# A joint root for three groups, and passes that begin in the drain of the last: a four-layer graph network on one Trainium2 core

## The chip, the cores and the metric

The kernel is one program on one core of a Trainium2 chip. The core has a matrix engine (TensorE, PE in the profile), a vector engine (VectorE, DVE), an activation engine (ScalarE, ACT), a general engine (GpSimd, POOL) and a synchronizing engine (SyncE, SP) that issues most DMAs. Each engine works through its own list of instructions in order; they meet in semaphores only. The metric is device time in microseconds for one execution, the median of several runs.

## What is computed

The input is x, 100000 nodes of 128 float32 features, and 25000 edges sorted by receiver. Four graph layers follow each other, each inside a residual connection and a normalization without weights:

```python
x = _layernorm(x + _L0_gnn_ref(x, src, dst, W, gamma, beta))   # relu(segment_sum(h[src]) @ W.T) + h, normalized
x = _layernorm(x + _L1_gnn_ref(x, W, attn_w, src, dst))        # attention over the edges of a receiver
x = _layernorm(x + _L2_gnn_ref(x, src, dst, ...))              # hn @ W_self + mean of hn[src] @ W_neigh + b
x = _layernorm(x + _L3_gnn_ref(x, edge_index, edge_type_9, ...))   # messages into a gated recurrent cell, nodes below 50000 are set, as written
```

Nodes that receive no message need no edge at all. For them the kernel computes all four layers densely, group by group; the rows of receiving nodes are computed again in "slot" passes, one slot for an edge.

## The kernel before

**Groups and rings.** A group is 1024 rows, 8 on each of 128 partitions (W = 8), 512 KB. 98 groups hold the nodes (ND), 25 groups the edge slots. Most buffers are rings of four (R = 4), some of two; group g uses r = g % 4. The large ones are slices of one SBUF tensor BUF: X_ (loaded rows), O_ and OW (rows to store), A_, A2_, A3_, M_ (masks, and two of the four xn).

**Phases and semaphores.** A Phase counts each stage of a pass on a semaphore: done(name, g) is what to wait for until stage name of group g is over, moved(name, g, r) the same for a DMA, old(g, n) says that a ring slot was used before. finish(engine, pass) waits until every stage and every DMA of a pass is over. unrolled(steps, stages) writes an engine's list: at step i it emits, in the order of the list, stage body for group i - offset. So each engine's order of work is written by hand, as pairs of offset and stage.

**AB** is the opening pass over all 98 groups. A group is loaded (X_), DVE takes its statistics (bn1, ag1), ACT the root (sq1), DVE reciprocal and shift (rc1, nm1: 1 / sd and -mean / sd), ACT applies them (xn), POOL multiplies by gamma (gm, L568), PE adds bias, x and xn in PSUM (y0), DVE takes statistics again (bn2, ag2), ACT three roots (roots, L1504 to L1506, as the second, third normalizations of a node without messages follow from one variance), DVE inverse (L843), shift (L855), factors (L850, fd), ACT applies (hn, L1515). store12 writes the row and two factors, 520 KB. PE turns the rows (trW), ACT evicts (ev, L1461), PE multiplies by the self weights (yw), DVE adds (third, x3, L865), takes statistics (bn3, ag3), ACT root (sq3), DVE r3 and nm2, ACT applies (x3, L1522; done name apa), and store3 writes 512 KB. bn is L735, ag L744, reciprocals of 8 columns L751, nm L757, roots of 8 columns L1433. ACT's order in a step is ev(g-5), hn(g-4), xn(g-1), x3(g-8), roots(g-3), sq3(g-6), sq1(g); DVE's is in the diff.

POOL has a second job in AB: 600 indirect DMAs, in batches of four, one or two batches behind each multiply (source rows, L577; home slots written, L587, and read back, L598). SP's step is load g, store12 of g-4, store3 of g-8; a load waits for xn and y of g-4.

**Behind AB** come L0 (slots of the first layer; POOL gathers the receivers' rows, L630, ring "own"; masks by SP), C1, L1, C2, L2, C3, L3. L0, L1, L2, L3 are slot passes; C1, C2, C3 run the gated cell of the last layer over a third of the dense groups each (33, 32, 33 steps), PE-turned (tr), evicted (ev, L1461), gated, with Newton steps on DVE in place of a root (L905 to L917). Beside C1, C2, C3 POOL gathers rows for the next slot pass (G1, G2, G3, L538), started by finish of the pass before. Between C1 and L1 lies a chain of small work on the edge sequence. Every engine calls finish for a pass before it begins the next, and SP too, so the first load of a pass is issued when the last store of the pass before has landed:

```python
                dense(f"C{k}", load, store, 7)
                finish(sp, f"C{k}")
...
            slot_phase("L0", None, (), same_d, 6, tab12)
            last_layer(1)
```

## Time and profile before

| | us |
|---|---|
| three runs, median (lowest to highest) | 3509.79 (3506.35 to 3512.66) |
| the profiled execution | 3505.65 |
| its span, first to last instruction | 3503.8 |
| busy in the span: DVE, PE, ACT, POOL | 2971.6, 2586.6, 2572.7, 1859.3 |
| AB, from the first statistics to the last nm on DVE | 78 to 1208 |
| L0; C1; small chain | 1218 to 1531; 1532 to 1842; 1842 to 1948 |
| L1; C2; L2 | 1951 to 2151; 2151 to 2450; 2450 to 2740 |
| C3; L3 | 2740 to 3050; 3051 to 3504 |

In the rows further down, a group's row has source line, engine, operation, output and input, shapes, count, then busy time and mean ns of one, then idle time of the engine just before them and what ended it. A timeline row has start, length, engine, line, operation and count; in brackets stands the idle time before it and who ended it. Instructions of one engine overlap at their ends, so what one costs is read from start to start. Busy is no proof of need: an instruction that is held up while it runs counts as busy.

### The profile page before, as it was taken

The page shows a single profiled execution, that of the slowest core. Times are in us where ns is not written, and L with a number is a line of the kernel's source. Part 1 is how long each engine was busy: PE and PEld are TensorE (multiplying, and loading weights), DVE is VectorE, ACT ScalarE, POOL GpSimd, SP SyncE. Part 2 cuts the span into 40 slices and gives each one's busy share as a digit, 9 for nine tenths or more (in the row PEclk, how much of TensorE's full clock was granted, in tenths as well). Part 3 has the DMA queues.
Part 4 walks back from the last instruction along what each step waited for, and adds up shares of the span by engine and source line. Part 5 has one row for each costly group of instructions (what it writes and reads, how often), then busy time and mean ns, then how long its engine had stood idle before and what let it go on. Part 6 is the DMA issues. An engine that isn't in the chain of part 4 may idle for free. (4 is left out here: it accounts for less than half of the span.)

```text
span 3503.8 us, 50706 instructions
## 1 busy us (share of the span) xinstructions
PE 2586.6 (74%) x10375; PEld 1496.5 (43%) x10375; DVE 2971.6 (85%) x13052; ACT 2572.7 (73%) x6495; POOL 1859.3 (53%) x1714
## 2 busy tenths in 40 slices
PE   0778888888887677768860466885777788599995
PEld 0345444444444444434430454443666444344442
DVE  4799999999999789959989796998999599677775
ACT  0799999999999857768880244887999588645453
POOL 0877777777777477747740003775000577324444
PEclk7898898988889888889985677998788899799998
DMA  1455554444434334435540894565444355423331
GB/s 44 138 175 170 179 149 140 137 143 140 143 137 146 140 112 145 133 99 169 173 137 16 253 289 155 170 174 145 137 147 143 118 168 175 129 76 103 103 102 54
DMA packets 230395, 490.89 MB, mean 140 GB/s; under 512 B 54642, under 2 KB 113138, under 8 KB 230086
## 3 DMA queue, kind: packets, MB, share of 16 engines
q1 hardware_dynamic: 178886, 410.12, 34.9%
q0 software_dynamic: 51200, 77.54, 9.9%
q14 instruction: 223, 1.83, 0.2%
q8 instruction: 86, 1.41, 0.2%
HBM read 277.95 MB, written 211.32 MB: 140 GB/s over the span
## 5 line engine op out<-in xcount | busy, mean ns | idle before, releaser
L538 POOL DMA_INDIRECT S<-t,homei x600 | 637.9, 1063 | 888.2 <-issue 880.9
L1173 PE MATMUL PS<-BUF,whT 128*128 128x512 f32 x1476 | 694.0, 602 | 3.6 <-ACT BUF L1461 3.6
L735 DVE BATCH_NORM_STATS2 st<-BUF 128x6 f32<-128x128 f32 x2952 | 603.5, 277 | 8.0 <-DMA BUF<-in_x_dram 4.1
L1188 PE MATMUL PS<-ident,BUF 128*128 128x128 f32 x2952 | 425.9, 290 | 235.3 <-DMA BUF<-t 75.4
L1188 PEld LDWEIGHTS PS<-ident,BUF 128*128 128x128 f32 x2952 | 356.7, 150 | 396.6 <-issue 268.3
L1173 PE MATMUL PS<-BUF,ident 128*128 128x512 f32 x984 | 522.4, 656 | 0.0
L1469 ACT ACTIVATE BUF<-BUF,nm,rs 128x128 f32<-128x128 f32 x1184 | 476.5, 527 | 21.4 <-DVE nm L757 21.4
L1173 PE MATMUL PS<-bias,ones 3*128 3x512 bf16 x492 | 210.2, 427 | 369.6 <-DVE BUF L865 189.3
L1575 ACT ACTIVATE BUF<-BUF,nm,rs 128x128 f32<-128x128 f32 x984 | 392.1, 479 | 40.6 <-DVE nm L911 40.1
L1173 PE MATMUL PS<-wsc,BUF 128*128 128x128 f32 x1968 | 398.2, 346 | 0.0
L744 DVE BATCH_NORM_AGGREGATE mv<-st 128x2 f32<-128x6 f32 x4536 | 357.6, 151 | 22.2 <-issue 0.2
L1173 PEld LDWEIGHTS PS<-BUF,whT 128*128 128x128 f32 x1476 | 260.3, 192 | 233.9 <-issue 226.8
L1173 PEld LDWEIGHTS PS<-wsc,BUF 128*128 128x128 f32 x1968 | 328.8, 243 | 73.4 <-issue 73.4
L552 POOL DMA_INDIRECT out_dram<-BUF,sci x200 | 196.9, 984 | 279.7 <-ACT BUF L1575 139.8
L568 POOL TENSOR_TENSOR BUF<-BUF,gam_b 128x1024 f32<-128x1024 f32 x98 | 230.9, 2356 | 199.1 <-ACT BUF L1469 198.3
L1522 ACT ACTIVATE BUF<-BUF,nm,rs 128x128 f32<-128x128 f32 x784 | 314.9, 522 | 0.0
L735 DVE BATCH_NORM_STATS2 st<-PS 128x6 f32<-128x128 f32 x1384 | 288.9, 283 | 26.1 <-PE PS L1173 23.3
L1173 PEld LDWEIGHTS PS<-bias,ones 3*128 3x128 bf16 x492 | 45.3, 92 | 602.9 <-issue 577.8
L1515 ACT ACTIVATE BUF<-PS,nm,rsq 128x128 f32<-128x128 f32 x784 | 283.5, 479 | 0.6 <-DVE nm L855 0.5
L1461 ACT ACTIVATE BUF<-PS 128x1024 f32<-128x1024 f32 (+1 forms) x271 | 254.8, 940 | 37.6 <-PE PS L1188 37.6
L1545 ACT ACTIVATE BUF<-BUF,col 128x1024 f32<-128x1024 f32 (+1 forms) x148 | 148.6, 1004 | 175.2 <-DVE BUF L951 100.9
L1447 ACT ACTIVATE BUF<-PS,nm,rs 128x128 f32<-128x128 f32 x600 | 217.9, 490 | 77.4 <-DVE nm L757 77.4
(217 smaller groups left out, 4618.6 us busy)
## 6 DMA issues: line engine op xcount, KB each, us to landing
t<-BUF SPq DMA_DIRECT2D x147, 520.0 KB
BUF<-t SPq DMA_DIRECT2D x147, 512.0 KB
t<-BUF SPq DMA_DIRECT2D x122, 512.0 KB, 2.9
BUF<-in_x_dram SPq DMA_DIRECT2D x97, 512.0 KB
out_dram<-BUF SPq DMA_DIRECT2D x97, 512.0 KB
BUF<-keep_d SPq DMA_DIRECT2D x50, 512.0 KB, 5.7
BUF<-same_d SPq DMA_DIRECT2D x25, 512.0 KB, 5.8
BUF<-take_d SPq DMA_DIRECT2D x25, 512.0 KB, 5.7
```

Of the source, the lines that this page charges most:

```text
L538: g_.indirect_dma_start(out=S[:, t, 0:width], out_offset=None, in_=table[:, :], in_offset=bass.IndirectOffsetOnAxis(ap=index[:, t:t + 1], ...
L568: g_.tensor_tensor(row, row, gam_b[:, :].unsqueeze(1).to_broadcast([P, W, D]), ALU.mult)\
L735: ins = v.bn_stats(stats[:, j, :], src_[:, j, :])
L744: ins = v.bn_aggr(mv[:, r, j, :], stats[:, j, :])
L1173: return te.matmul(o, a, b, start=start, stop=stop)
L1188: ins = te.transpose(o[:, j, :], source[:, j, :], ident[:, :])
L1447: ins = s.activation((rows or (lambda r: ring(O_, r, n)))(r)[:, j, :], source(r)[:, j, :], ACT.Identity, bias=nm2[:, r, j:j + 1], scale=rs ...
L1461: s.activation(dest(r), source, ACT.Copy).then_inc(st[name], 1)
L1469: ins = s.activation(dest[:, j, :], source[:, j, :], ACT.Identity, bias=nm1[:, r, j:j + 1], scale=rs1[:, r, j:j + 1])
L1515: ins = s.activation(wrow(r)[:, j, :], wide(2 * (r % 2))[:, j, :], ACT.Identity, bias=nm3[:, r, j:j + 1], scale=rsq[:, r, 2, j:j + 1])
L1522: ins = s.activation(ring(A3_, r)[:, j, :], ring(A3_, r)[:, j, :], ACT.Identity, bias=nm2[:, r, j:j + 1], scale=rs2[:, r, j:j + 1])
L1575: ins = s.activation(Y(r)[:, j, :], Y(r)[:, j, :], ACT.Identity, bias=nm2[:, r, j:j + 1], scale=rs2[:, r, j:j + 1])
```

## The change

The change has two parts, and an order of SP that goes with them.

1. **Joint root in AB.** The three normalizations that DVE and ACT work on in one step belong to groups i (first), i - 3 (second) and i - 6 (third). Their variances go to one buffer, mvj. arguments(i) forms five arguments in three DVE operations (the three of the second group by two products), one ACT root of 40 columns takes them all (sqj), one reciprocal of 40 columns follows (inverse, at i + 1), and two operations make the shifts (shift for the second, shifts for first and third). DVE's and ACT's orders in a step are new. The pass has six more steps for the joint stages. SP's step is load g, store12 of g-7, store3 of g-9.
2. **Passes that begin in the drain.** unrolled takes a third number, steps more or fewer. The first four loads of C1, C2, L2, C3 and L3 are emitted on SP between the last stores of the pass before (first_four), each with waits for what used its buffer last. The finish calls of DVE, PE and ACT at a pass's end go; a wait for the whole of the last pass stands at the first y (DVE), the first gates or transposes (PE), or the first apply (ACT). L0's four masks are issued behind AB's last store, and POOL gathers the first four groups of L0's receiver rows as soon as their slots are free. L1 loads its weights (lda) and masks before its rows. The turned ranks move to bank 7 and are copied to sS before C2.

The core of the diff:

```diff
 def unrolled(steps, stages):
 
-    lag = max(o for o, _ in stages)
+    stages = [(o, body, (more + [0])[0]) for o, body, *more in stages]
+    lag = max(o + more for o, _, more in stages)
     for i in range(steps + lag):
-        for o, body in stages:
-            if 0 <= i - o < steps:
+        for o, body, more in stages:
+            if 0 <= i - o < steps + more:
                 body(i - o, (i - o) % R)
...
+    MID, LATE = 3, 6
...
+        ph["AB"] = phase(ND, "bn1 ag1 xn gm y bn2 ag2 fd hn tr ev yw x3 bn3 ag3 apa", "ldx sto st2")
+        ph["ABJ"] = phase(ND + LATE, "arg:3 sqj rcj nmj shj", "")
...
             q = ph["AB"]
...
-            unrolled(q.steps, [(0, load), (4, store12), (8, store3)])
-            finish(sp, "AB")
+            unrolled(q.steps, [(0, load), (7, store12), (9, store3)])
+            qa = ph["AB"]
+            for r in range(R):
+                if r < 2:
+                    sp.wait_ge(*qa.moved("st2", last_in(qa, r + 2), r + 2))
+                    hold()
+                else:
+                    sp.wait_ge(*qa.done("y", last_in(qa, r)))
+                    hold()
+                sp.dma_start(flat(ring(M_, r)), spread(same_d, r, W)).then_inc(rg["ldm"][r], 16)
+
+            def slot_phase(name, table, freed_x, keep, lag, dest, take=None, rows=lambda r: OW[:, r], early=False, ahead=()):
...
                     if take is not None:
...
                         sp.dma_start(flat(ring(A_, r % 2)), spread(take, g, W)).then_inc(rg["lda"][r], 16)
+                    if table is not None and take is None:
+                        load_x(q, g, r, tiles(slots(table), g, W)[:, :, 0:D], freed_x, prior=ph["C2"], was=("y",))
                     if q.old(g):
...
+                    elif early:
+                        sp.wait_ge(*ph["C2"].done("w", ph["C2"].steps - 1))
...
                     sp.dma_start(flat(ring(M_, r)), spread(keep, g, W)).then_inc(rg["ldm"][r], 16)
+                    if take is not None:
+                        load_x(q, g, r, tiles(slots(table), g, W)[:, :, 0:D], freed_x)
...
+                def later(g, r):
+                    load(g + R, r)
+                return load, [(R, later, -R) if early else (0, load), (lag, store)] + list(ahead)
...
+                    load_x(q, g, r, nodes(tab3, g + g0), ("y",), prior=ph[AHEAD[f"C{k}"]], was=freed)
...
+            def first_four(q, body, late):
+
+                return (q.steps + late, body, R - q.steps)
...
+            def load3(g, r):
+                if q3.old(g):
+                    sp.wait_ge(*q3.done("y", g - R))
+                    hold()
+                else:
+                    sp.wait_ge(*ph["C3"].done("y", ph["C3"].steps - 1))
+                    hold()
+                sp.dma_start(ring(X_, r, 4), tiles(slots(tab3), g, 4)).then_inc(rg["ldx"][r], 16)
...
+            load_c1, c1 = last_layer(1, ("y", "rel"))
+            _, l0 = slot_phase("L0", None, (), same_d, 6, tab12, early=True, ahead=[first_four(ph["L0"], load_c1, 3)])
+            load_l2, l2 = slot_phase("L2", tab12, ("ya", "u"), keep2_d, 6, tab3, rows=lambda r: ring(O_, r), early=True)
+            load_c2, c2 = last_layer(2, ("ya",), [first_four(ph["C2"], load_l2, 3)])
+            _, l1 = slot_phase("L1", tab12, ("ya",), keep1_d, 4, tab12, take1_d, ahead=[first_four(ph["L1"], load_c2, 1)])
+            load_c3, c3 = last_layer(3, ("ya", "u"), [first_four(ph["C3"], load3, 3)])
+            l2 = l2 + [first_four(ph["L2"], load_c3, 3)]
+
+            unrolled(ph["L0"].steps, l0)
+            unrolled(ph["C1"].steps, c1)
+            finish(sp, "C1")
...
+            unrolled(ph["L1"].steps, l1)
+            unrolled(ph["C2"].steps, c2)
+            unrolled(ph["L2"].steps, l2)
+            unrolled(ph["C3"].steps, c3)
...
-            finish(pool, "AB")
...
+                else:
+                    pool.wait_ge(*qa.done("xn", last_in(qa, r)))
+                    hold()
+                    pool.wait_ge(*qa.done("y", last_in(qa, r)))
                     hold()
...
                 def relu(g, r):
+                    if g == 0:
+                        finish(dve, "AB")
+                        step(v.memset(ones, 1.0), "one0")
...
+            def arguments(i, k):
+                for g, name in ((i, "ag1"), (i - MID, "ag2"), (i - LATE, "ag3")):
+                    if 0 <= g < ND:
+                        dve.wait_ge(*q.done(name, g))
+                v.tensor_scalar(arg[:, k, 0:3, :], mvj[:, k, :, :, 1], EPS, None, ALU.add).then_inc(st["arg"], 1)
+                dve.wait_ge(*qj.done("arg", i, 1))
+                hold()
+                v.scalar_tensor_tensor(arg[:, k, 3, :], arg[:, k, 1, :], EPS, mvj[:, k, 1, :, 1], ALU.mult, ALU.add)\
+                    .then_inc(st["arg"], 1)
+                dve.wait_ge(*qj.done("arg", i, 2))
+                hold()
+                v.scalar_tensor_tensor(arg[:, k, 4, :], arg[:, k, 3, :], EPS, mvj[:, k, 1, :, 1], ALU.mult, ALU.add)\
+                    .then_inc(st["arg"], 1)
+
+            def inverse(i, k):
+                dve.wait_ge(*qj.done("sqj", i))
+                v.reciprocal(rsj[:, k], sdj[:, k]).then_inc(st["rcj"], 1)
+
+            def shift(i, k):
+                dve.wait_ge(*qj.done("rcj", i))
+                v.scalar_tensor_tensor(nmj[:, k, 1, :], mvj[:, k, 1, :, 0], -1.0, rsj[:, k, 4, :], ALU.mult, ALU.mult)\
+                    .then_inc(st["shj"], 1)
+
+            def shifts(i, k):
+                dve.wait_ge(*qj.done("rcj", i))
+                v.scalar_tensor_tensor(nmj[:, k, 0:3:2, :], mvj[:, k, 0:3:2, :, 0], -1.0, rsj[:, k, 0:3:2, :], ALU.mult, ALU.mult)\
+                    .then_inc(st["nmj"], 1)
+
+            def joint_ag(name, after, stats, kind, late):
+                def f(g, r):
+                    dve.wait_ge(*q.done(after, g))
+                    hold()
+                    for j in range(W):
+                        ins = v.bn_aggr(mvj[:, (g + late) % R, kind, j, :], stats[:, j, :])
+                    ins.then_inc(st[name], 1)
+                return f
...
+                k = (g + MID) % R
+                dve.wait_ge(*qj.done("rcj", g + MID))
...
+                v.tensor_tensor(OW[:, r, :, D:DF].rearrange("p t k -> p k t"), rsj[:, k, 1:4:2, :],
+                                sdj[:, k, 4:5, :].to_broadcast([P, 2, W]), ALU.mult).then_inc(st["fd"], 1)
...
             unrolled(q.steps, [
-                (4, inverse),
-                (4, shift),
-                (6, third),
-                (1, rc_stage(q, "rc1", "sq1", sd1, rs1)),
-                (4, factors),
-                (1, nm_stage(q, "nm1", "rc1", mv1, rs1, nm1)),
+                (1, inverse, LATE),
                 (6, bn_stage(q, "bn3", st3, O3, lambda g, r: q.done("x3", g))),
+                (1, shift, LATE),
+                (1, shifts, LATE),
+                (0, bn_stage(q, "bn1", st1, lambda r: ring(X_, r), lambda g, r: q.moved("ldx", g, r))),
                 (3, bn_stage(q, "bn2", st2, lambda r: wide(2 * (r % 2)), lambda g, r: q.done("y", g))),
-                (3, ag_stage(q, "ag2", "bn2", st2, mv2)),
-                (7, rc_stage(q, "r3", "sq3", sd2, rs2)),
-                (6, ag_stage(q, "ag3", "bn3", st3, mv3)),
-                (0, bn_stage(q, "bn1", st1, lambda r: ring(X_, r), lambda g, r: q.moved("ldx", g, r))),
-                (7, nm_stage(q, "nm2", "r3", mv3, rs2, nm2)),
-                (0, ag_stage(q, "ag1", "bn1", st1, mv1))])
-            finish(dve, "AB")
-
-            finish(dve, "G0")
+                (6, joint_ag("ag3", "bn3", st3, 2, LATE)),
+                (0, joint_ag("ag1", "bn1", st1, 0, 0)),
+                (3, joint_ag("ag2", "bn2", st2, 1, MID)),
+                (5, factors),
+                (0, arguments, LATE),
+                (5, third)])
             ones = OW[:, :, :, D:DF]
-            step(v.memset(ones, 1.0), "one0")
             layer0()
...
+                    if g == 0:
+                        finish(dve, AHEAD[name])
...
+            dve.wait_ge(*PEQ.at("rdeg"))
+            step(v.tensor_copy(sS[:, :], PS[:, 7, 0:T]), "rdeg")
...
+                    if g == 0 and name == "C1":
+                        finish(pe, "L0", ("sto", "sdp", "sdr"))
+                    if g == 0 and name == "C2":
+                        pe.wait_ge(*ph["L1"].done("wt", ph["L1"].steps - 1))
...
+                    if g == 0 and prior is not None:
+                        prior()
...
             def xn(g, r):
-                act.wait_ge(*q.done("nm1", g))
+                act.wait_ge(*qj.done("nmj", g))
...
-            def roots(g, r):
-                act.wait_ge(*q.done("ag2", g))
-                vv = mv2[:, r, :, 1]
-                s.activation(sdq[:, r, 0, :], vv, ACT.Sqrt, bias=epsc[:, :]).then_inc(st["sq2"], 1)
-                s.activation(sdq[:, r, 1, :], vv, ACT.Sqrt, bias=epsc2[:, :], scale=1.0 + EPS).then_inc(st["sq2"], 1)
-                s.activation(sdq[:, r, 2, :], vv, ACT.Sqrt, bias=epsc3[:, :], scale=1.0 + EPS + EPS * EPS)\
-                    .then_inc(st["sq2"], 1)
+                for j in range(W):
+                    ins = s.activation(xn_ring(r)[:, j, :], ring(X_, r)[:, j, :], ACT.Identity, bias=nmj[:, r, 0, j:j + 1],
+                                       scale=rsj[:, r, 0, j:j + 1])
+                ins.then_inc(st["xn"], 1)
+
+            def roots(i, k):
+                act.wait_ge(*qj.done("arg", i))
+                s.activation(sdj[:, k], arg[:, k], ACT.Sqrt, bias=zeroc[:, 0:1]).then_inc(st["sqj"], 1)
...
-                act.wait_ge(*q.done("nm3", g))
...
+                k = (g + MID) % R
                 for j in range(W):
...
             unrolled(q.steps, [
-                (5, copy(q, "ev", "tr", lambda r: ring(A2_, r % 2), wide(4), "yw", 2)),
                 (4, hn),
                 (1, xn),
-                (8, x3),
-                (3, roots),
-                (6, root(q, "sq3", "ag3", sd2, var(mv3))),
-                (0, root(q, "sq1", "ag1", sd1, var(mv1)))])
-            finish(act, "AB")
-            act.wait_ge(*V.at("one0"))
+                (0, roots, LATE),
+                (7, x3),
+                (4, copy(q, "ev", "tr", lambda r: ring(A2_, r % 2), wide(4), "yw", 2))])
...
+                emptied = copy(q, "ev", "tr", lambda r: XT(r), wide(0), "ot", R)
+                def evict(g, r):
+                    if g == 0 and AHEAD[name] != "L2":
+                        act.wait_ge(rg["sto"][3], ph[AHEAD[name]].end[("sto", 3)])
+                    emptied(g, r)
+                (4, apply_stage(q, ybank(2), prior=lambda: finish(act, "C2"))),
+            for r in (2, 3):
+                act.wait_ge(rg["sto"][r], ph["C3"].end[("sto", r)])
```

## Rows read from the trace of the kernel before

**Rows 1.** The page's head and its part 1, for the whole span.

```profile
span 3503.8 us, 50706 instructions
...
PE 2586.6 (74%) x10375; PEld 1496.5 (43%) x10375; DVE 2971.6 (85%) x13052; ACT 2572.7 (73%) x6495; POOL 1859.3 (53%) x1714
```

**Rows 2.** Instructions that read the tile gam_b, POOL's, over the whole span.

```profile
L568 POOL TENSOR_TENSOR BUF<-BUF,gam_b x98: 2338/2355/2385, 86.2 to 1172.8; 128x1024 f32<-128x1024 f32 x98
```

**Rows 3.** Busy time by stretches, the middle of AB.

```profile
190.00:1173.00 983.00, 806.08 (x3130) 466.66 (x3128) 937.74 (x5474) 941.66 (x2607) 717.26 (x620) 0.89 0.45 150
```

**Rows 4.** Timeline of ACT, one pass of AB.

```profile
599.88 2.89 ACT L1515 ACTIVATE BUF<-PS,nm,rsq 128x128 f32<-128x128 f32 x8
...
605.69 3.20 ACT L1522 ACTIVATE BUF<-BUF,nm,rs 128x128 f32<-128x128 f32 x8
608.77 0.32 ACT L1504 ACTIVATE sdq<-mv,epsc 128x8 f32<-128x8 f32 x1
...
609.72 1.03 ACT L1461 ACTIVATE BUF<-PS 128x1024 f32<-128x1024 f32 x1
610.62 1.86 ACT L1515 ACTIVATE BUF<-PS,nm,rsq 128x128 f32<-128x128 f32 x5
```

**Rows 5.** Timeline of DVE, the same pass of AB.

```profile
601.23 0.20 DVE L751 RECIPROCAL rs<-sd 128x8 f32<-128x8 f32 x1
...
607.59 0.78 DVE L757 SCALAR_TENSOR_TENSOR nm<-mv,rs 128x8 f32<-128x8 f32 x1
...
609.50 0.30 DVE L843 RECIPROCAL rsq<-sdq 128x24 f32<-128x24 f32 x1 [0.57 <-ACT sdq L1506]
...
610.04 2.15 DVE L865 SCALAR_TENSOR_TENSOR BUF<-BUF,PS 128x128 f32<-128x128 f32 x8
```

**Rows 6.** Timeline of DVE, the next pass of AB.

```profile
612.11 0.19 DVE L751 RECIPROCAL rs<-sd 128x8 f32<-128x8 f32 x1
...
618.48 2.47 DVE L757 SCALAR_TENSOR_TENSOR nm<-mv,rs 128x8 f32<-128x8 f32 x1
```

**Rows 7.** Timeline of POOL, the gamma multiplies of both passes.

```profile
606.00 2.35 POOL L568 TENSOR_TENSOR BUF<-BUF,gam_b 128x1024 f32<-128x1024 f32 x1 [2.80 <-ACT BUF L1469]
...
618.55 2.37 POOL L568 TENSOR_TENSOR BUF<-BUF,gam_b 128x1024 f32<-128x1024 f32 x1
```

**Rows 8.** Timeline of ACT, the last of five roots in the next pass.

```profile
621.53 0.30 ACT L1433 ACTIVATE sd<-mv,epsc 128x8 f32<-128x8 f32 x1 [1.09 <-DVE mv L744]
```

**Rows 9.** Groups by line and form, DVE from 300 to 1100 us.

```profile
L757 DVE SCALAR_TENSOR_TENSOR nm<-mv,rs 128x8 f32<-128x8 f32 x142 | 118.3, 833 | 0.0
```

**Rows 10.** Groups by line and form, POOL from 300 to 1100 us.

```profile
L568 POOL TENSOR_TENSOR BUF<-BUF,gam_b 128x1024 f32<-128x1024 f32 x71 | 167.3, 2356 | 95.6 <-ACT BUF L1469 95.1
```

**Rows 11.** Timeline of ACT, its first work of C1, C2, L2, C3, L3.

```profile
1538.82 1.02 ACT L1461 ACTIVATE BUF<-PS 128x1024 f32<-128x1024 f32 x1 [7.33 <-PE PS L1188]
...
2156.72 1.02 ACT L1461 ACTIVATE BUF<-PS 128x1024 f32<-128x1024 f32 x1 [8.51 <-PE PS L1188]
...
2456.31 1.28 ACT L1433 ACT_TABLE_LOAD   x1 [10.03 <-DMA BUF<-t]
...
2746.34 1.02 ACT L1461 ACTIVATE BUF<-PS 128x1024 f32<-128x1024 f32 x1 [9.50 <-PE PS L1188]
...
3055.18 0.60 ACT L1461 ACTIVATE BUF<-PS 128x512 f32<-128x512 f32 x1 [8.44 <-PE PS L1188]
```

**Rows 12.** Timeline of DVE, its first scan and second relu of L0.

```profile
1221.44 2.29 DVE L792 TENSOR_TENSOR_SCAN BUF<-BUF,PS 128x1024 f32<-128x1024 f32 x1 [3.42 <-DMA BUF<-same_d]
...
1240.62 1.23 DVE L806 SCALAR_TENSOR_TENSOR BUF<-PS,BUF 128x1024 f32<-128x1024 f32 x1 [4.52 <-DMA BUF<-in_x_dram,dgi]
```

**Rows 13.** Timeline of DVE, two steps of a Newton chain in C1.

```profile
1577.57 0.17 DVE L913 TENSOR_TENSOR nwt<-rs 128x16 f32<-128x16 f32 x1
1577.85 0.17 DVE L915 SCALAR_TENSOR_TENSOR nwt<-nwt 128x16 f32<-128x16 f32 x1
```

**Rows 14.** Timeline of DVE, the last ya of L2.

```profile
2729.33 1.23 DVE L767 TENSOR_TENSOR PS<-PS,BUF 128x1024 f32<-128x1024 f32 x1 [3.21 <-PE PS L1173]
```

154 lines of the change are left out of this document (64 added, 90 removed).

## The prediction, made before the changed kernel was built or run

> **What bounds the kernel now.** I read the page first, then the busy time by stretches, then single passes of the opening loop in the timelines of ACT, DVE and POOL, and last what the engines waited for where one pass ends and the next begins. The profiled execution took 3505.65 us, 1.85 more than its span [rows 1]; the median of the three runs is 4.1 us above it, so sums are made against 3505.65 and 4.1 is added at the end. No engine is busy for the whole span (DVE 85%, PE 74%, ACT 73%), so the span has to be read stage by stage.
>
> The opening pass, AB, is the largest stage. Its 98 gamma multiplies on POOL start from 86.2 to 1172.8 [rows 2]. Between 190 and 1173 us, 87 groups long, DVE is busy 937.7 of 983 us and ACT 941.7 [rows 3]: 11.3 us a group, with two engines at 95%. One pass of ACT shows why [rows 4]: hn at 599.88, xn done before 605.69, x3 there, the five roots from 608.77, the eviction at 609.72, the next hn at 610.62. That is 10.74 us with nothing idle. The pass of DVE beside it runs from 601.23 to 612.11 [rows 5, 6], 10.88 us; in it DVE waited 0.57 us for a root, and the nm of L757 took 0.78 us where others take 0.17, so its own work is 9.70 us. In the next pass that nm takes 2.47 us, from 618.48 on [rows 6]; POOL's multiply of 2.37 us starts at 618.55 [rows 7]. The nm holds up ag1 behind it, and ACT's root waits 1.09 us for that [rows 8]. Over 142 such nm the mean is 833 ns [rows 9], 0.66 us over 0.17 each, 1.33 us a group. So AB is ACT at 10.75 us, plus some 0.55 us that DVE's stall behind POOL's multiply passes on to it. POOL is close behind: in 800 us and 71 groups the multiply waited 95.1 us for xn [rows 10], so POOL needs (800 - 95.1) / 71 = 9.93 us a group.
>
> The passes behind it (L0, C1, L1, C2, L2, C3, L3) begin after a full stop: last result, store, landing, then loads, landing, first transposes. ACT shows five of these stops: 7.33, 8.51, 10.03, 9.50 and 8.44 us of idle [rows 11]. Entering L0, DVE waits 3.42 us for the mask and then, among others, 4.52 us for gathered rows [rows 12].
>
> **Part 1, the joint root.** ACT loses five small activations a group, from 608.77 to 609.72, 0.95 us [rows 4]. It gains one of 40 columns: one of 8 takes 0.19 us start to start (five in 0.95), the eviction of 1024 columns 0.90, so 32 more columns cost (0.90 - 0.19) / 1016 x 32 = 0.02: 0.21 us. ACT's pass becomes 10.74 - 0.95 + 0.21 = 10.0 us. DVE loses three reciprocals and three nm: 0.54 us from 609.50 to 610.04 for the wide pair [rows 5], and 0.09 for each of the four others, 0.9 in all. It gains one reciprocal of 40 columns (8 take 0.20 us, 24 take 0.30 [rows 5], so 0.40), two nm (0.2), and three small operations for the root's arguments, of which the second and third each wait for the one before. Newton's steps are such a chain, 0.28 us apart [rows 13]; with a wait for ag2 ahead of them I take 0.77. What falls away is ag2's wait close behind bn2, some 0.25. DVE's own work becomes 9.70 - 0.9 + 1.37 - 0.25 = 9.9 us. The arguments, which the trace doesn't show, cost 0.3 us at least (0.1 each without gaps) and 1.1 at most (each waits 0.36).
>
> The loop now goes from DVE (arguments of step i) to ACT (root i) and back (inverse i) once a step. Let ACT's hn start at A. xn ends at A + 5.8 [rows 4], the root follows, inverse can start at A + 6.2, shift stands 2.0 us behind it (inverse, bn3) at A + 8.2, and the next hn is due at A + 10.0: 1.8 us of slack. On DVE the arguments are ready some 7.7 us after inverse, where the root takes them at 8.0, and third (2.07 us) covers the round trip. The hand-over is hidden while DVE's pass stays under 10.4 us or so.
>
> What becomes of the stall decides the size. POOL's multiply starts 0.2 us behind xn when POOL is idle, and later when eight indirect DMAs stand before it: 12.55 us from one multiply to the next [rows 7], some 5 less with four. On time it lies beside third, inverse and bn3, none of which pairs two SBUF tensors; only such pairs are seen stretched. Late by 12.5 - 10.4 = 2.1 us, in every second group, it reaches the shift and holds it for 0.3 to 2.2 us. Two passes of ACT then take 20.8 us. I take **10.4 us a group**; the lower end is 10.1 (ACT 10.0, POOL 9.93), the upper 10.8. (11.3 - 10.4) x 87 = 78 us, between 43 and 104. The first ten groups run at POOL's pace and give nothing. The drain is a step of x3 shorter: 3 us. Part 1: **81 us**.
>
> The Trainium skill, GPSIMD Engine Reference, Specifications, says that the SBUF interfaces of GpSimd are shared with VectorE and contended by VectorE's instructions with two SBUF inputs. The trace agrees for nm. By this rule two argument operations, shift, shifts and factors are all exposed, one more than before; its worst outcome is rival B.
>
> **Part 2, SyncE's stores at 7 and 9.** store12(g) moves from behind load g+4 to behind load g+7, store3(g) from g+8 to g+9. The rows stored by store12(g) are written again by hn(g+4), two steps of 10 us after the y that load g+7 waits for; third(g+4) wants its rows 9 us after store3(g) is issued. Both are hidden: 0 us. If that cover were gone, hn would wait for a landing; the nearest row is the mask's 3.42 us [rows 12]. fd now comes at step 5, so a store at 4 would have held the next load; at 7 it doesn't.
>
> **Part 3, passes that begin in the drain.** The next pass's first loads now stand between the last stores on SyncE, behind waits for y, ya, u or rel of the last groups. What is late next, for each stop of [rows 11], in order:
> - L0 to C1: the first transposes wait for the last apply and lie beside ACT's last dots. The whole 7.3.
> - L1 to C2: PE has the length of ACT's last apply for DVE's copy of the ranks and eight transposes. 8.4 of 8.51.
> - C2 to L2: DVE starts at once, but its first ag1 takes about as long as ACT's last applies. 9 of 10.03.
> - L2 to C3: loads wait for ya of the last group, done at 2730.56 [rows 14], 6.3 us before ACT is free at 2736.84; a load lands in some 4. 9.4 of 9.50.
> - C3 to L3: ACT must see two stores of C3 landed. 7.7 of 8.44.
>
> These make 41.8 us. In L1 the load that is needed first is issued first: 1.5. AB to L0: the masks are issued behind the last store, not behind its landing (3 us of the 3.42), and receiver rows of four groups are gathered in the drain, so the waits of the first relu's for POOL's gathers go; the row shows the largest, 4.52 [rows 12], and four smaller ones make it 9.5. Part 3: **56 us**, between 30 (half of each stop comes back as a wait for a load) and 64 (no stop at all). POOL's rounds of table gathers are no new bound: each begins with the landed stores of a pass and is over before the pass beside it ends, and C2 and C3 begin only some 8 us earlier against them.
>
> **Sum.** 3505.65 - 81 - 56 = 3368.7; plus 4.1: **3373 us**.
>
> **Rivals.**
> A. DVE, not ACT, bounds AB, and its stall stays at 1.33 us: 9.9 + 1.33 = 11.2 us a group. AB gives 9 + 3 us; 3510 - 68 = 3442. For it: DVE's share is as high as ACT's [rows 3]. Against it: the operations that can stall now stand elsewhere against xn.
> B. Slower. The multiply meets the arguments or the shift in every group, 2.37 us [rows 7]. DVE's pass is 12.3 us, and 87 x 1.0 us are lost against 56 won: 3510 + 31 = 3541. It decides from a mean stall of 2.0 us a group on (9.9 + 2.0 = 11.3 + 56 / 87). For it: POOL is late in every second group. Against it: the arguments lie 4 us ahead of the multiply's start.
> C. The stops don't go: loads come early, but apply, landing or table load is late next and half remains: 3373 + 26 = 3399.
> D. The joint root ties three groups to the slowest, 10.8 us a group: 3373 + 35 = 3408.
>
> **Chances.** Forecast (10.1 to 10.6 us a group, stops mostly gone: 3348 to 3392) 0.58; C or D 0.22; A 0.13; B 0.07. The range leaves out A and B: 3345 to 3420. A measurement of this kernel can tell 0.2%, 7 us, from no change. Faster 0.92, same 0.02 (part of B), slower 0.06.
>
> **What would show it.** ACT's pass in AB at 10.0 to 10.4 us with one root in it; the last gamma multiply near 1095 instead of 1172.8; two-tensor operations of DVE that have a mean under 0.4 us; arguments 0.28 apart; the idle times of rows 11 under 1 us; L0's first relu's without a wait for gathered rows. The prediction is wrong if DVE is without idle in AB at 11 us a group (A), if arguments or shifts take 2 us in every group (B), if ACT's first eviction of a pass still waits for PE behind a DMA (C), or if ACT waits for arguments (D).

## The result, and the profile of the changed kernel

The changed kernel takes 3389.13 us (median of 4 runs, 3388.84 to 3389.45); the kernel before took 3508.07 beside it (4 runs, 3504.69 to 3512.66). The ratio is 0.966, with a 95% interval of 0.9643 to 0.9677: 119 us less, where 137 were forecast. The forecast of 3373 us is 16 us low; 3389 lies in its range. The head of the profile's page and its part 1:

```profile
span 3387.7 us, 50480 instructions
...
PE 2565.2 (76%) x10375; PEld 1467.6 (43%) x10375; DVE 2926.7 (86%) x13089; ACT 2501.2 (74%) x6109; POOL 1848.7 (55%) x1713
```

ScalarE has 386 instructions fewer, VectorE 37 more [rows 1]. The opening pass by stretches (columns as in [rows 3]: the stretch and its length, busy time of PE, weight loads, DVE, ACT and POOL, then granted clock, DMA share and GB/s), and the gamma multiplies:

```profile
190.00:1113.00 923.00, 788.82 (x3155) 440.43 (x3154) 887.28 (x5494) 882.74 (x2274) 721.43 (x623) 0.93 0.53 160
```

```profile
L612 POOL TENSOR_TENSOR BUF<-BUF,gam_b x98: 2339/2356/2390, 88.9 to 1113.3; 128x1024 f32<-128x1024 f32 x98
```

The last multiply starts at 1113.3, 59.5 us earlier than in [rows 2]; the forecast had it near 1095, 78 earlier. One pass in the timelines of ACT, DVE and POOL (start, length; in brackets the idle time before and who ended it):

```profile
608.54 2.88 ACT L1594 ACTIVATE BUF<-PS,nmj,rsj 128x128 f32<-128x128 f32 x8
611.28 3.23 ACT L1579 ACTIVATE BUF<-BUF,nmj,rsj 128x128 f32<-128x128 f32 x8
614.36 0.37 ACT L1585 ACTIVATE sdj<-arg,zeroc 128x40 f32<-128x40 f32 x1
614.58 3.23 ACT L1602 ACTIVATE BUF<-BUF,nmj,rsj 128x128 f32<-128x128 f32 x8
617.65 1.06 ACT L1540 ACTIVATE BUF<-PS 128x1024 f32<-128x1024 f32 x1
619.63 2.90 ACT L1594 ACTIVATE BUF<-PS,nmj,rsj 128x128 f32<-128x128 f32 x8 [0.92 <-DVE nmj L911]
```

```profile
604.03 0.17 DVE L902 SCALAR_TENSOR_TENSOR arg<-arg,mvj 128x8 f32<-128x8 f32 x1
...
608.14 0.14 DVE L911 SCALAR_TENSOR_TENSOR nmj<-mvj,rsj 128x8 f32<-128x8 f32 x1
...
613.20 0.18 DVE L895 TENSOR_SCALAR arg<-mvj 128x24 f32<-128x24 f32 x1
613.52 0.17 DVE L898 SCALAR_TENSOR_TENSOR arg<-arg,mvj 128x8 f32<-128x8 f32 x1
613.83 0.17 DVE L902 SCALAR_TENSOR_TENSOR arg<-arg,mvj 128x8 f32<-128x8 f32 x1
614.06 2.16 DVE L944 SCALAR_TENSOR_TENSOR BUF<-BUF,PS 128x128 f32<-128x128 f32 x8
616.13 0.40 DVE L907 RECIPROCAL rsj<-sdj 128x40 f32<-128x40 f32 x1
...
617.94 1.66 DVE L911 SCALAR_TENSOR_TENSOR nmj<-mvj,rsj 128x8 f32<-128x8 f32 x1
```

```profile
604.65 2.35 POOL L612 TENSOR_TENSOR BUF<-BUF,gam_b 128x1024 f32<-128x1024 f32 x1 [1.15 <-ACT BUF L1579]
...
617.18 2.38 POOL L612 TENSOR_TENSOR BUF<-BUF,gam_b 128x1024 f32<-128x1024 f32 x1
```

ACT does hn at 608.54, xn, one root at 614.36, x3, and the eviction at 617.65, which takes 0.90 start to start. So the next hn could begin at 618.55, 10.01 us behind the last. It begins at 619.63, because the shift of VectorE starts at 617.94 and is done at 619.60; the shift of the pass before took 0.14 us (608.14). POOL's multiply began at 617.18, 2.8 us behind the root, and it ends (619.56) with the shift. This happens in every second group: 37 of 76 shifts take over 1 us, and their mean is 0.871 us (groups by line and form, DVE, 300 to 1100 us):

```profile
L911 DVE SCALAR_TENSOR_TENSOR nmj<-mvj,rsj 128x8 f32<-128x8 f32 x76 | 66.2, 871 | 0.0
```

Multiplies lie some 12.5 and 8.6 us apart by turns (604.65 to 617.18 is a long one); from the eleventh (194.2) to the last it is 919.1 / 87 = 10.56 us a group, against 11.31 before.

ACT's first work of C1, C2, L2, C3 and L3 (the first eviction; in L2 the table load, as in [rows 11]):

```profile
1459.59 1.00 ACT L1540 ACTIVATE BUF<-PS 128x1024 f32<-128x1024 f32 x1
...
2069.81 1.02 ACT L1540 ACTIVATE BUF<-PS 128x1024 f32<-128x1024 f32 x1 [0.63 <-PE PS L1262]
...
2360.84 1.28 ACT L1510 ACT_TABLE_LOAD   x1
...
2640.40 1.02 ACT L1540 ACTIVATE BUF<-PS 128x1024 f32<-128x1024 f32 x1 [0.41 <-PE PS L1262]
...
2943.35 0.60 ACT L1540 ACTIVATE BUF<-PS 128x512 f32<-128x512 f32 x1 [0.74 <-issue]
```

Stops of 7.33 to 10.03 us [rows 11] are now at most 0.74.

The entry into L0 is another matter. DVE's first scan of L0 in the changed kernel, and what stood ahead of the scan of [rows 12] in the kernel before:

```profile
1161.83 2.29 DVE L840 TENSOR_TENSOR_SCAN BUF<-BUF,PS 128x1024 f32<-128x1024 f32 x1 [11.40 <-DMA BUF<-same_d]
```

```profile
1217.91 0.11 DVE L887 MEMSET BUF<- 128x64 f32 x1 [9.48 <-DMA t<-BUF]
```

Before, DVE waited 9.48 us for the last stores and 3.42 for the mask; now it waits 11.40 in one piece. From the last multiply to this scan it is 48.6 us before and 48.5 now.

### The profile page after: what moved, and what is told of

Its sections match the earlier page's. It is cut to its first block and busy times, and to the rows that moved or that the text cites. A ratio compares the mean times of both kernels' runs of the same rounds, so it can differ in the third digit from the quotient of the medians.

```text
span 3387.7 us, 50480 instructions
## 1 busy us (share of the span) xinstructions
PE 2565.2 (76%) x10375; PEld 1467.6 (43%) x10375; DVE 2926.7 (86%) x13089; ACT 2501.2 (74%) x6109; POOL 1848.7 (55%) x1713
## 5 line engine op out<-in xcount | busy, mean ns | idle before, releaser
L582 POOL DMA_INDIRECT S<-t,homei x600 | 629.2, 1049 | 867.0 <-issue 858.7
L1262 PEld LDWEIGHTS PS<-ident,BUF 128*128 128x128 f32 x2952 | 346.9, 149 | 420.6 <-issue 221.9
L1651 ACT ACTIVATE BUF<-BUF,nm,rs 128x128 f32<-128x128 f32 x984 | 392.1, 479 | 40.5 <-DVE nm L984 40.3
L1247 PE MATMUL PS<-wsc,BUF 128*128 128x128 f32 x1968 | 368.6, 326 | 0.0
L1247 PEld LDWEIGHTS PS<-wsc,BUF 128*128 128x128 f32 x1968 | 302.2, 225 | 65.4 <-issue 65.4
L1594 ACT ACTIVATE BUF<-PS,nmj,rsj 128x128 f32<-128x128 f32 x784 | 283.3, 473 | 51.6 <-DVE nmj L911 51.6
L1579 ACT ACTIVATE BUF<-BUF,nmj,rsj 128x128 f32<-128x128 f32 x784 | 314.6, 520 | 4.0 <-DVE nmj L916 4.0
L1602 ACT ACTIVATE BUF<-BUF,nmj,rsj 128x128 f32<-128x128 f32 x784 | 314.2, 515 | 0.0
L783 DVE BATCH_NORM_STATS2 st<-PS 128x6 f32<-128x128 f32 x1384 | 288.2, 279 | 21.0 <-PE PS L1247 18.4
L1247 PEld LDWEIGHTS PS<-BUF,ident 128*128 128x128 f32 x984 | 178.9, 202 | 194.4 <-issue 194.4
```

The lines of the kernel that those rows point to most:

```text
L582: g_.indirect_dma_start(out=S[:, t, 0:width], out_offset=None, in_=table[:, :], in_offset=bass.IndirectOffsetOnAxis(ap=index[:, t:t + 1], ...
L783: ins = v.bn_stats(stats[:, j, :], src_[:, j, :])
L1247: return te.matmul(o, a, b, start=start, stop=stop)
L1262: ins = te.transpose(o[:, j, :], source[:, j, :], ident[:, :])
L1579: ins = s.activation(xn_ring(r)[:, j, :], ring(X_, r)[:, j, :], ACT.Identity, bias=nmj[:, r, 0, j:j + 1], scale=rsj[:, r, 0, j:j + 1])
L1594: ins = s.activation(wrow(r)[:, j, :], wide(2 * (r % 2))[:, j, :], ACT.Identity, bias=nmj[:, k, 1, j:j + 1], scale=rsj[:, k, 4, j:j + 1])
```

## The experiments

In what follows, theory and rival are those of the expectation printed just above.

**The two parts, each alone.** One kernel has the joint root, the new order of the opening pass and the stores at 7 and 9, with every full stop left in; the other has the drain starts only. Against the changed kernel the edits are, in their core:

```diff
 # joint root alone: the stops stay
+            finish(sp, "AB")            # likewise on DVE, PE and ACT, behind every pass
...
 # drain starts alone: separate roots, old order
-unrolled(q.steps, [(0, load), (7, store12), (9, store3)])
+unrolled(q.steps, [(0, load), (4, store12), (8, store3)])
```

> The kernel before with the joint root, the new order of the opening pass and SyncE's stores at 7 and 9; every pass still begins after a full stop. Theory, from the trace of the changed kernel: ScalarE's last work of the opening pass ends 58.3 us earlier there (1155.85 against 1214.14), and all of that is the joint root's. This kernel then takes 3508 - 58 = 3450 us, with multiplies 10.56 us apart and the five stops of 7 to 10 us as before. Rival, the prediction's own terms: the joint root is worth 81 us and the drain starts take something of it back (loads and gathers of the next pass beside the last groups): 3427 us. Other rival: the two parts overlap, and with the full stop kept the joint root is worth under 50 us: over 3458 us.

> The kernel before with passes that begin in the drain of the last, and nothing else: separate roots and SyncE's stores at 4 and 8 in the opening pass. Theory: the parts add, and this one is worth what the changed kernel's trace shows behind the opening pass, 57.8 us: 3508 - 58 = 3450 us, with the multiplies 11.31 us apart as in the kernel before. The prediction's term was 56 us (3452). Rival: some of what was gained behind the opening pass comes from the joint root (it ends the pass with DVE free earlier): under 50 us here, over 3458 us.

Measured: 3444.16 us for the joint root alone (ratio 0.9827, 0.9811 to 0.9844) and 3447.59 for the drain starts alone (0.9836, 0.9819 to 0.9853), both against 3505.58: 61.4 and 58.0 us less. The sum, 119.4, is what both give together (119). The parts add; none takes anything back from the other. Both theories, 3450, come within 6 us; the prediction's own 3427 for the first does not. With the joint root alone multiplies lie 10.56 us apart, with the drain starts alone 11.31. So the joint root was over-estimated by some 20 us (81 against 61), and the sum for the drain starts was near (56 against 58). What the new orders of DVE and ACT would give without the joint root was not run, so the 61 us belong to both together.

**Six indirect DMAs behind each multiply.** The fetches are dealt out in halves:

```diff
-                for t in range(4 * g, 4 * g + 4):
+                for t in range(4 * g + 2 * h, 4 * g + 2 * h + 2):
...
-                while fetches * ND < 3 * GS * (k + 1):
+                while fetches * ND < 6 * GS * (k + 1):
+                    f, h = fetches // 2, fetches % 2
```

> The changed kernel with POOL's indirect DMAs of the opening pass dealt out six behind each multiply (now and then eight), instead of four and eight by turns; their number and order stay. Theory: the pass takes 10.56 us instead of 10.0 because the multiply behind eight indirect DMAs starts some 2.8 us late and holds the shift (1.66 us instead of 0.14, every second group), for which hn waits 0.93 us. With six, POOL needs 6 x 1.29 + 2.36 = 10.1 us at most between multiplies, less than ScalarE's 10.02 plus little, the multiply is never late, the shift has a mean under 0.3 us instead of 0.87, multiplies are 10.0 to 10.15 us apart, and the time is 3389 - 87 x 0.5 = 3345 us (3340 to 3353). Rival: the long shift is not the late multiply's doing (a wait for the reciprocal's write, or every shift shares the port in some way): mean stays near 0.87 and the time at 3389. Second rival: POOL itself bounds the pass with even batches (its issue gaps add up): 10.3 us a group, 3366.

Measured: 3343.99 us (0.9537, 0.9517 to 0.9557), 10.09 us a group. Shift of DVE and multiply of POOL, groups from 300 to 1100 us:

```profile
L912 DVE SCALAR_TENSOR_TENSOR nmj<-mvj,rsj 128x8 f32<-128x8 f32 x79 | 30.3, 384 | 0.0
```

```profile
L612 POOL TENSOR_TENSOR BUF<-BUF,gam_b 128x1024 f32<-128x1024 f32 x77 | 182.1, 2365 | 4.2 <-ACT BUF L1580 3.3
```

The shift's mean fell from 871 to 384 ns (under 300 expected; 5 of 79 take over 1 us), and with it went 45 us. The theory's price holds, and so does its cause, the multiply that falls on the shift. Its words "never late" do not. One multiply (POOL), the root of its pass (ACT) and the shift (DVE), and the opening pass by stretches:

```profile
612.28 2.37 POOL L612 TENSOR_TENSOR BUF<-BUF,gam_b 128x1024 f32<-128x1024 f32 x1
```

```profile
610.56 0.38 ACT L1586 ACTIVATE sdj<-arg,zeroc 128x40 f32<-128x40 f32 x1
```

```profile
614.33 0.35 DVE L912 SCALAR_TENSOR_TENSOR nmj<-mvj,rsj 128x8 f32<-128x8 f32 x1
```

```profile
190.00:1067.00 877.00, 759.63 (x3121) 423.49 (x3119) 837.96 (x5443) 869.89 (x2251) 718.84 (x619) 0.95 0.54 168
```

The multiply starts 1.7 us behind the root and ends at 614.65, so it holds the shift for 0.2 us only. What hurts is not that a multiply is late, but that it is late by the 2.8 us that put it on the shift. Now ACT is busy for 869.9 of 877 us: ScalarE's own pass of 10.0 us bounds AB, as the prediction had it for its lower end. POOL has no slack beside it. Its multiply waits 4.2 us in 800, and multiplies lie 10.0 us apart where it writes home slots and 9.8 where it gathers.

**The shifts ahead of bn3**, to get them through before the late multiply:

```diff
+                (1, shift, LATE),
+                (1, shifts, LATE),
                 (6, bn_stage(q, "bn3", st3, O3, lambda g, r: q.done("x3", g))),
-                (1, shift, LATE),
-                (1, shifts, LATE),
```

> The changed kernel with shift and shifts of the opening pass ahead of bn3 instead of behind it, directly behind the reciprocal; four and eight indirect DMAs by turns as they are. Theory: the late multiply starts 2.8 us behind xn's end, the shifts are now done 2.5 to 2.6 us behind it, so they get through ahead of it; in the other groups they meet the last 0.3 us of a punctual multiply. Shift mean 0.2 to 0.4 us, 10.0 to 10.2 us a group, 3340 to 3360 us. Rival: hn is held by VectorE's pass as a whole and not by the shift's place: 3389. Second rival: the shifts now meet the multiply in every group (margin only 0.2 us) and the pass is as slow as it was or slower: 3389 to 3420.

Measured: 3440.02 us (0.9813, 0.9796 to 0.9829), 51 us slower than the changed kernel; 11.18 us a group. The theory is wrong. The second rival has the sign, but its 3420 is 20 us short. Timelines of DVE, POOL and ACT:

```profile
594.74 2.75 DVE L911 SCALAR_TENSOR_TENSOR nmj<-mvj,rsj 128x8 f32<-128x8 f32 x1
...
603.77 2.27 DVE L934 TENSOR_TENSOR BUF<-rsj,sdj 128x16 f32<-128x16 f32 x1
```

```profile
595.09 2.36 POOL L612 TENSOR_TENSOR BUF<-BUF,gam_b 128x1024 f32<-128x1024 f32 x1
...
603.65 2.34 POOL L612 TENSOR_TENSOR BUF<-BUF,gam_b 128x1024 f32<-128x1024 f32 x1 [1.15 <-ACT BUF L1579]
```

```profile
606.78 0.33 ACT L1585 ACTIVATE sdj<-arg,zeroc 128x40 f32<-128x40 f32 x1 [3.31 <-DVE arg L902]
```

The shift meets a multiply and takes 2.75 us. In the next pass hn and xn come early against VectorE's order, and the multiply behind that xn meets the factors (2.27 us). What follows is worse than a late hn: the arguments stand behind the factors, and the root waits 3.31 us for them. 21 of 72 shifts and 17 of 72 factors are held over 1 us. bn3 between reciprocal and shift had kept VectorE's contended operations away from the multiply.

**Both of these edits.**

> Six indirect DMAs behind each multiply, and shift and shifts ahead of bn3 (the edits of even6 and shift_first together). With six, the multiply starts 1.6 us behind the root's start and ends 4.0 behind it; the shift behind bn3 starts 3.7 behind the root and is held for 0.2 us. Ahead of bn3 it starts 2.5 behind the root, in the midst of the multiply. Theory: it is held till 4.0, 1.3 to 1.5 us in every pass; VectorE's own 9.8 us become 11.2, which is more than ScalarE's 10.02 and POOL's 10.08, so the pass takes 10.8 to 11.3 us and the time is 3344 + 87 x (0.7 to 1.2) = 3405 to 3450, as slow as with the shifts first and four and eight. It is then the place of the shift against the multiply that counts. Rival: what made the shifts-first kernel slow was the late multiply of every second group; with six it is gone, and the time is 3344 or a few us less.

Measured: 3365.37 us (0.9601, 0.9585 to 0.9617): 21 us slower than six indirect DMAs alone. Neither side was right. The multiply here mostly starts 0.3 to 0.4 us behind the root, and only 6 of 77 shifts are held over 1 us, so the theory, which had every pass pay, falls. But one held operation brings the next, and without bn3 in between such an incident reaches the arguments (timelines of DVE and ACT):

```profile
600.55 2.54 DVE L912 SCALAR_TENSOR_TENSOR nmj<-mvj,rsj 128x8 f32<-128x8 f32 x1
...
610.19 2.91 DVE L903 SCALAR_TENSOR_TENSOR arg<-arg,mvj 128x8 f32<-128x8 f32 x1
```

```profile
613.13 0.33 ACT L1586 ACTIVATE sdj<-arg,zeroc 128x40 f32<-128x40 f32 x1 [4.04 <-DVE arg L903]
```

The next multiply starts 12.8 us behind that of 610.70, not 10.1. So the shift is better behind bn3, and dealing out POOL's work is what pays.

**The multiply in four instructions of 256 columns.**

```diff
+                for h in range(4):
+                    row = xn_ring(r)[:, 2 * h:2 * h + 2, :]
+                    ins = g_.tensor_tensor(row, row, gam_b[:, :].unsqueeze(1).to_broadcast([P, 2, D]), ALU.mult)
+                ins.then_inc(st["gm"], 1)
```

> The changed kernel with POOL's gamma multiply of the opening pass cut into four instructions of 256 columns, the indirect DMAs four and eight by turns as they are. Theory: an operation of VectorE on two SBUF tensors is held until the multiply in hand ends (shift 617.94 to 619.60 beside the multiply 617.18 to 619.56), so between two quarters it gets in: the long shifts fall from 1.5 us of waiting to 0.6 at most, their mean from 0.87 to 0.3 or 0.5 us, and the pass takes 10.1 to 10.3 us: 3347 to 3366 us. Rival: POOL keeps what is shared from one instruction to the next when they stand back to back, the mean stays 0.87 us or grows, and four instructions add 0.2 to 0.4 us to POOL's 9.93: 3389 to 3410.

Measured: 3375.72 us (0.9624, 0.9608 to 0.964), 13 us less than the changed kernel, 10.43 us a group. The quarters on POOL, and the second of the two shift operations (shifts) on DVE, groups from 300 to 1100 us:

```profile
L613 POOL TENSOR_TENSOR BUF<-BUF,gam_b 128x256 f32<-128x256 f32 x305 | 211.9, 733 | 1.0
```

```profile
L917 DVE SCALAR_TENSOR_TENSOR nmj<-mvj,rsj 128x16 f32<-128x16 f32 x76 | 33.6, 443 | 0.0
```

No shift takes over 0.78 us now (2.93 with the whole multiply): VectorE gets in between two quarters. But shifts is held by the next quarter (443 ns instead of 164), and four quarters are 2.78 us of POOL instead of 2.36. That is what keeps the gain below the expected 23 to 42 us: the quarters wait 1.0 us in 800, where the whole multiplies waited 44, so POOL now sets the pace, and 9.93 + 0.42 is 10.35 us a group.

**SyncE's stores at 5 and 8, at 6 and 8, and at 7 and 9 in the kernel before.** Only the two lags in `unrolled` change.

> The changed kernel with SyncE's stores at 5 and 8 in place of 7 and 9 (5 is the earliest that its order allows, since the factors of a group are made in its fifth step behind bn1 of that step, which needs the load of that step). The prediction holds that the lags are worth 0 at either value that leaves the loads free, and that a store ahead of its factors would hold the next load: here store12(g) waits for the factors 9 us into its step, and the load of the next group is issued behind it, half a pass before bn1 needs it. Theory: a load lands in some 3 to 4 us, bn1 of the next step begins some 5 us behind the factors; hidden or nearly: 3386 to 3395. Rival: the load comes late, bn1 waits 1 us or more each group: 3389 + 87 = 3476 or more.

> The changed kernel with SyncE's stores at 6 and 8. Theory from the run with 5 and 8: what costs there is that store12(g) waits for factors made in the same step (603.01 to 604.99), so the next load is issued behind them (606.07), lands at 611.39 and bn1 waits 1.53 us for it; this ring of factors, store, load and bn1 is 11.3 us long, and it puts the multiply on the factors and the arguments. At 6 the factors are those of the step before, the ring is gone, and the time is that of 7 and 9: 3389 (3385 to 3394). Rival: two steps of margin are needed, or 8 instead of 9 for store3 costs as well (it waits for the x3 of the step before): over 3400.

> The kernel before with SyncE's stores at 7 and 9 in place of 4 and 8, nothing else. Theory: there the factors and hn of a group are made in its fourth step, and the opening pass is bounded by ScalarE and VectorE; a later store frees nothing that is waited for. 3506, no difference that can be measured. Rival: at 4 the load stands behind a wait for factors of the same step in the kernel before as well, and 7 and 9 give some of the gain by themselves: 3450 to 3500.

Measured: 5 and 8 give 3551.76 us (1.0117, 1.01 to 1.0134), 1.2% slower than the kernel before; 6 and 8 give 3387.01 (0.9664, 0.9649 to 0.9678) and 7 and 9 in the kernel before 3504.87 (0.9997, 0.9987 to 1.0006), both as expected. With 5 and 8, the timelines of SP, DVE and POOL, and the groups of DVE from 300 to 1100 us:

```profile
605.09 0.32 SPq L407 DMA_DIRECT2D t<-BUF  x1
605.52 0.36 SPq L383 DMA_DIRECT2D t<-BUF  x1
606.07 0.65 SPq L377 DMA_DIRECT2D BUF<-in_x_dram  x1
```

```profile
603.01 1.98 DVE L934 TENSOR_TENSOR BUF<-rsj,sdj 128x16 f32<-128x16 f32 x1
...
611.39 1.65 DVE L783 BATCH_NORM_STATS2 st<-BUF 128x6 f32<-128x128 f32 x8 [1.53 <-DMA BUF<-in_x_dram]
...
616.31 2.20 DVE L895 TENSOR_SCALAR arg<-mvj 128x24 f32<-128x24 f32 x1
```

```profile
616.07 2.41 POOL L612 TENSOR_TENSOR BUF<-BUF,gam_b 128x1024 f32<-128x1024 f32 x1 [0.93 <-ACT BUF L1579]
```

```profile
L783 DVE BATCH_NORM_STATS2 st<-BUF 128x6 f32<-128x128 f32 x1028 | 207.2, 274 | 79.6 <-DMA BUF<-in_x_dram 79.6
...
L934 DVE TENSOR_TENSOR BUF<-rsj,sdj 128x16 f32<-128x16 f32 x65 | 57.5, 884 | 0.0
L898 DVE SCALAR_TENSOR_TENSOR arg<-arg,mvj 128x8 f32<-128x8 f32 x65 | 29.1, 448 | 9.8 <-DVE arg L895 0.5
L895 DVE TENSOR_SCALAR arg<-mvj 128x24 f32<-128x24 f32 x65 | 27.9, 430 | 1.0
```

The factors are ready at 604.99, then both stores are issued, then the load, at 606.07. It has landed when bn1 starts, at 611.39, 1.53 us after bn1 could have used it. 65 passes in 800 us are 12.3 us each (12.4 from the eleventh multiply to the last): 9.80 of VectorE's own, 1.2 of waiting for loads (79.6 us in all), and 1.3 of held factors and arguments, because the multiply now falls on them. The expectation for 5 and 8 had this as its rival and chose the other side: "lands in some 3 to 4 us" was 5.3 with two stores of 520 and 512 KB issued just ahead.

**The masks of L0 between the last stores.** In the changed kernel DVE stands still for 11.40 us ahead of L0's first scan, at 1161.83, and SP issues the masks behind the last store:

```profile
1146.64 9.63 SPq L383 DMA_DIRECT2D t<-BUF  x3
1156.38 2.09 SPq L422 DMA_DIRECT2D BUF<-same_d  x4
```

```diff
+            def masks(g, r):
+                for m in {ND - 3: (0,), ND - 2: (1, 2), ND - 1: (3,)}.get(g, ()):
+                    mask(m)
+            unrolled(q.steps, [(0, load), (7, store12), (9, store3), (9, masks)])
```

> The changed kernel with the first masks of L0 issued between the last three stores of the opening pass (mask 0 behind the store of the third last group, masks 1 and 2 behind the second last, 3 behind the last) and not behind all. Theory: VectorE stands still for 11.40 us there (1150.43 to 1161.83), because mask 0 is issued at 1156.38 behind a store that waits for the last x3, and lands 5.4 us later; issued some 4 to 5 us earlier the first scan begins at 1156 to 1158: 4 us less, 3385. Rival: the first relu waits for the landing of the last stores and for PE's copies anyhow, and nothing is gained: 3389.

Measured: 3381.86 us (0.9642, 0.9626 to 0.9658), 7 us less than the changed kernel. The first scan (DVE) and the first mask (SP):

```profile
1154.16 2.29 DVE L845 TENSOR_TENSOR_SCAN BUF<-BUF,PS 128x1024 f32<-128x1024 f32 x1 [3.09 <-DMA BUF<-same_d]
```

```profile
1148.32 0.36 SPq L422 DMA_DIRECT2D BUF<-same_d  x1
```

The mask is issued 8 us earlier and the first scan starts 7.7 us earlier, at 1154.16; the expectation had both 2 to 4 us later than that.

**One stop back, between C3 and L3.**

```diff
-            load_c3, c3 = last_layer(3, ("ya", "u"), [first_four(ph["C3"], load3, 3)])
+            load_c3, c3 = last_layer(3, ("ya", "u"))
...
+            finish(sp, "C3")            # likewise on DVE, PE and ACT
```

> The changed kernel with one full stop back, between C3 and L3: loads, ScalarE, VectorE and PE of L3 begin when C3 has ended and landed. The prediction put this stop at 7.7 us. Theory, from the trace of the changed kernel: 12 us, since the last apply of C3 ends 104.1 us earlier than before and the span 116.1 us earlier; the first work of L3 (evictions, the first scan) now lies beside the last applies of C3, so its filling of the pipeline (ScalarE's next idle time of 4.21 us in the kernel before) is covered too: 3401. Rival: the stop alone, 7.7: 3397.

Measured: 3395.19 us (0.9682, 0.9666 to 0.9698), 6.1 more than the changed kernel; ACT's idle time there is 7.58 us again. The theory of 12 fell, the prediction's 7.7 is near.

**The best version** has six indirect DMAs and early masks.

> The changed kernel with both gains that the runs so far showed: six indirect DMAs behind each multiply (3344 us alone) and the masks of L0 issued between the last stores (7 us alone). They lie in different stretches (190 to 1067 us, and the end of the opening pass), so they add: 3344 - 7 = 3337 us. Rival: POOL bounds the opening pass now (in the trace with six its multiply waits only 4 of 800 us for xn), so at the pass's end its own receiver gathers are late, the early masks meet them and the 7 us are gone: 3344.

Measured: 3338.54 us (5 runs, 3331.16 to 3341.03; ratio 0.9525, 0.9512 to 0.9538), 51 us less than the changed kernel. Against six indirect DMAs alone that is 5 us, and the spread of the two separates it neither from the 7 expected nor clearly from nothing. Their profiled executions do speak against the rival: DVE waits 12.97 us ahead of L0's first scan with six alone and 1.54 with the early masks, and from this scan to the end both take 2221 us.

## Why the prediction was right, and by what it was off

The sign, the range and the two main mechanisms held; the size of the joint root did not, nor did the terms for the drain of AB and the mask. By the traces, against the forecast's terms (the drain of AB and the entry into L0 are read together, from the last multiply to C1's first eviction, by [rows 2, 11] and the rows above):

| | forecast | measured |
|---|---|---|
| AB, eleventh to last multiply | 78 | 64.8 |
| AB, up to the eleventh multiply (188.9 before, 194.2 after) | 0 | -5.3 |
| drain of AB, L0, C1's start (3 + 12.5 + 7.3) | 22.8 | 19.7 |
| L1, C2's start (1.5 + 8.4) | 9.9 | 7.7 |
| L2 and C3's start (9 + 9.4) | 18.4 | 19.0 |
| L3's start | 7.7 | 5.9 |
| L3 to the end | 0 | 4.3 |
| sum (span 3503.8 to 3387.7) | 136.8 | 116.1 |

- **What bounds AB**: right. ACT's pure pass is 10.01 us (forecast 10.0), VectorE's own pass 616.13 - 606.33 = 9.80 (9.9). The arguments take 0.86 us from 613.20 to 614.06 (0.77), their steps 0.32 apart (0.28), the wide reciprocal 0.31 start to start (0.40).
- **The stall, the step that failed in size.** The prediction had the multiply late by 2.1 us in every second group, holding the shift, and two passes of ACT at 20.8 us. The late multiply starts 2.8 us behind the root (0.3 when punctual, so 2.5 late), the shift waits till its end, hn begins 1.08 us late, and two passes are 10.01 + 11.09 = 21.1 us. That is 0.16 us a group, 13 of the 21 us. The prediction gave the hold as 0.3 to 2.2 us and took from it a loss of 0.8 per pair, without following it through to hn's start. Its 1.8 us of slack ahead of hn were not there either. It let inverse start at A + 6.2, when the root is done, and the shift at A + 8.2. But VectorE is still in third then: with A = 608.54, inverse starts at 616.13, A + 7.6, and the shift at A + 9.4, 0.6 us before hn is due. Six indirect DMAs a group, which take the multiply off the shift and leave VectorE's and ScalarE's orders as they are, gave 10.09 us, and cutting the multiply shortens the hold with it; so the cause is shown.
- **The beginning of the pass, a step left out.** "The first ten groups run at POOL's pace and give nothing" missed 5.3 us, in three pieces. The first statistics start 1.6 us later (79.75 against 78.17), and this is not the change's: the kernel before with the stores at 7 and 9 starts them at 79.62, and over all the runs they start from 78.17 to 80.59. From there the first multiply comes 1.1 us later (88.9 against 86.2 in all), behind the three argument operations and the wide reciprocal, which now stand between the statistics and the first shifts. The other 2.6 us are two waits of POOL, of 1.31 us each, for xn of the eighth and the tenth group (161.21 and 182.00); in the kernel before POOL waits for no xn between the first multiply and the eleventh.
- **The drain of AB, a term with the wrong sign.** It was to be 3 us shorter. ACT's last two roots, of which one is shown, wait 3.01 and 2.83 us for arguments:

```profile
1149.38 0.33 ACT L1585 ACTIVATE sdj<-arg,zeroc 128x40 f32<-128x40 f32 x1 [2.83 <-DVE arg L902]
```

  With no other groups left to work on, the way from VectorE to ScalarE and back is waited for in the last steps, for the groups that share a root together. ACT's last work of AB ends 58.3 us earlier and POOL's last multiply starts 59.5 earlier: 1 us lost, not 3 won.
- **Part 2 at 0**: right for 7 and 9 (0.9997 in the kernel before). The remark that a store ahead of its factors holds the next load had the right mechanism too, but no price, and already at 5, where the store waits for factors of its own step, the price is the largest of the study: 163 us. The lag is no part of the gain, it is a condition for it; 6 and 8 fulfil it as well.
- **Part 3 at 56 us**: 58.0 when run alone. The five stops went [rows 11], and the three lines of the table that hold the last four of them are within 2.2 us of the forecast. At the entry into L0 the mechanism was half right. The first relu's no longer wait for gathered rows, and from the first scan to C1's first eviction it is 19.6 us less, where 16.8 were forecast. But the mask issued behind the last store is waited for almost as long as stores and mask were before (11.40 us against 9.48 + 3.42); the 3 us put at it and the 3 of the drain came to 0.1 together, and the experiment with early masks took 7 back. So the sum is better than its terms, which is partly luck. The 4.3 us inside L3 are not the stop's, since putting it back costs 6.1, and they can't be told from spread: from L3's first eviction to the end the profiled executions of the kernel before and of the two that keep its L3 take 447.3 to 448.7 us, and those with L3 as in the changed kernel 443.3 to 447.4.
- **Rivals.** A (11.2 us a group), B (every group), C (half of the stops; at most 0.74 us are left) and D (ScalarE waits for arguments throughout) did not come. D's sign, a root that waits for arguments, is there only in the drain. B came in other kernels: with the stores at 5 and 8, and in part with the shifts first, the multiply falls on factors and arguments, and both are over 11 us a group. B's margin, "the arguments lie 4 us ahead of the multiply's start", was too wide: with a punctual multiply they are through at 604.20 and it starts at 604.65. In the changed kernel's order 0.45 us was enough; in the others it was not there.

## What to carry to other kernels

When three engines are near the same load, the mean of each is not enough: a helper that is late in every second group, by just as much as puts it on another engine's operation, costs 0.47 us a group here although its load is the same, and dealing its work out evenly (10.56 to 10.09 us) was worth more than any other edit tried on top of the change. Joining small steps of several groups saves instructions in the steady state and costs a little at both ends of the loop. Before moving an operation away from a contended moment, ask what else moves with it: the phase between two engines is set by their waits, and an earlier shift only brought the multiply onto the next operation.
